# Reordering four engines around both halves of attend, with the FFN's centring made by a matrix, in a six-layer local-attention transformer

## The edit

TensorE's order within a quarter becomes: projections 0 and 1, transposes 1 and 0 of q, both halves of attend, the transposes of k, projections 2, 4 and 3, at j = 2 the first half of the FFN's up-projection, projection 5, the scores. The other engines' steps are put in another order too: among them ScalarE's exponentials stand at the start of the next quarter and VectorE's sums of them at the end of the same one, GpSimd's division at its end, the FFN's deviation in the next quarter, and VectorE's addition of the attention ahead of the guard. The rings' keys follow. A matrix `centre_w`, the identity less `mean_w`, takes the place of `mean_w` in the first FFN matmul, so that PSUM holds x less its mean, which ScalarE copies to `xc`; before, PSUM held the mean and VectorE subtracted it.

```diff
--- before.py
+++ after.py
@@ -141,9 +141,10 @@
 def a_ring_keys():
     keys = []
     for j in range(GT):
-        keys += [("qkv", j, 0), ("qkv", j, 1), ("att", j, 0), ("att", j, 1), ("qkv", j, 2), ("qkv", j, 4), ("qkv", j, 5), ("qkv", j, 3)]
+        keys += [("qkv", j, 0), ("qkv", j, 1), ("att", j, 0), ("att", j, 1), ("qkv", j, 2), ("qkv", j, 4), ("qkv", j, 3)]
         if j == 2:
             keys += [("up", j, c) for c in range(3)]
+        keys += [("qkv", j, 5)]
         if j == 3:
             keys += [("up", j, c) for c in range(3, 6)]
         if j == 3:
@@ -154,10 +155,10 @@
 def x_ring_keys():
     keys = []
     for j in range(GT):
-        keys += [("qkT", j, 0), ("qkT", j, 1)]
+        keys += [("qkT", j, 1), ("qkT", j, 0), ("qkT", j, 2)]
         if j == 0:
             keys += [("mean", j, 0)]
-        keys += [("qkT", j, 2), ("qkT", j, 3)]
+        keys += [("qkT", j, 3)]
         if j == 0:
             keys += [("var", j, 0)]
         keys += [("wo", j, 0)]
...
@@ -184,6 +185,7 @@
         mask_sb = sbuf(root, "mask_sb", [P, SEQ])
         mask_bf = sbuf(root, "mask_bf", [P, 8, SEQ], BF16)
         mean_w = sbuf(root, "mean_w", [P, P])
+        centre_w = sbuf(root, "centre_w", [P, P])
...
@@ -556,6 +558,7 @@
                                 dve.wait_ge(const_loaded, 80)
                                 tables(dve, 0)
                                 prepared(nc.vector.tensor_copy(ident_bf[:, :], ident_sb[:, :]))
+                                prepared(nc.vector.tensor_tensor(centre_w[:, :], ident_sb[:, :], mean_w[:, :], ALU.subtract))
...
@@ -708,7 +711,7 @@
                     b = a_ring.bank(("qkv", j, c))
                     w = slice(c * 512, (c + 1) * 512)
                     pe.wait_ge(a_free[b], a_ring.nth(("qkv", j, c), it) - 1)
-                    if c == 5 and runs(it, j, AT_LAG):
+                    if c == 3 and runs(it, j, AT_LAG):
                         pe.wait_ge(oT_high_done, n - AT_LAG + 1)
...
@@ -794,7 +797,7 @@
                     key = ("mean", 0, 0)
                     b = x_ring.bank(key)
                     pe.wait_ge(x_free[b], x_ring.nth(key, it) - 1)
-                    nc.tensor.matmul(psum[:, X0 + b, :], mean_w[:, :], group_of(it)[:, :, 0:SEQ], start=True,
+                    nc.tensor.matmul(psum[:, X0 + b, :], centre_w[:, :], group_of(it)[:, :, 0:SEQ], start=True,
                                      stop=True).then_inc(x_full[b], 1)
 
                 def mean_square(it):
@@ -839,35 +842,31 @@
                     for j in range(GT):
                         if runs(it, j, 0):
                             project(it, j, 0)
+                            project(it, j, 1)
                         if runs(it, j, QK_LAG):
+                            transpose_qk(it, j, 1)
                             transpose_qk(it, j, 0)
-                        if runs(it, j, 0):
-                            project(it, j, 1)
                         if runs(it, j, AT_LAG):
                             attend(it, j, 0)
+                            attend(it, j, 1)
                         if runs(it, j, QK_LAG):
-                            transpose_qk(it, j, 1)
-                        if runs(it, j, AT_LAG):
-                            attend(it, j, 1)
-                        if runs(it, j, 0):
-                            project(it, j, 2)
+                            transpose_qk(it, j, 2)
                         if j == 0 and has_ffn(it):
                             mean_x(it)
                         if runs(it, j, QK_LAG):
-                            transpose_qk(it, j, 2)
-                        if runs(it, j, 0):
-                            project(it, j, 4)
-                            project(it, j, 5)
-                        if runs(it, j, QK_LAG):
                             transpose_qk(it, j, 3)
                         if runs(it, j, 0):
+                            project(it, j, 2)
+                            project(it, j, 4)
                             project(it, j, 3)
                         if j == 2 and has_ffn(it):
                             ffn_up(it, j, 0)
+                        if runs(it, j, 0):
+                            project(it, j, 5)
+                        if runs(it, j, QK_LAG):
+                            score(it, j)
                         if j == 0 and has_ffn(it):
                             mean_square(it)
-                        if runs(it, j, QK_LAG):
-                            score(it, j)
                         if j == 3 and has_ffn(it):
                             ffn_up(it, j, 1)
                         if runs(it, j, AT_LAG):
...
@@ -970,7 +969,7 @@
                     nc.scalar.activation(rstd[:, :], lnv[:, :], ACT.Exp, scale=-0.5).then_inc(rstd_done, 1)
 
                 def exponentials(it, j):
-                    m = it * GT + j - QK_LAG
+                    m = it * GT + j - P_LAG
                     act.wait_ge(s_done, known(m + 1))
                     nc.scalar.activation(p_sb[:, :, :], s_sb[:, :, :], ACT.Exp).then_inc(exp_done, 1)
 
@@ -983,6 +982,12 @@
                                              bias=lp[0:w, PBG + c:PBG + c + 1]).then_inc(a_free[b], 1)
                     nc.scalar.preload_act_table_set(LN_EXP_SET)
 
+                def centre(it):
+                    key = ("mean", 0, 0)
+                    b = x_ring.bank(key)
+                    act.wait_ge(x_full[b], x_ring.nth(key, it))
+                    nc.scalar.copy(xc[:, :], psum[:, X0 + b, :]).then_inc(x_free[b], 1)
+
...
@@ -990,60 +995,62 @@
 
                 def turn(it):
                     for j in range(GT):
+                        if j == 1 and has_ffn(it):
+                            deviation(it)
+                        if j == 2 and has_ffn(it):
+                            normalized_high(it)
+                        if j == 1 and has_ffn(it):
+                            take_parameters(it)
+                        if runs(it, j, P_LAG):
+                            exponentials(it, j)
                         if runs(it, j, 0):
                             square(it, j, 0)
-                            next_shift(it, j)
                         if runs(it, j, 1):
                             norm_logs(it, j)
-                        if j == 2 and has_ffn(it):
-                            normalized_high(it)
+                        if runs(it, j, QK_LAG):
+                            take_qkT(it, j, 1)
                         if runs(it, j, 0):
                             square(it, j, 1)
                         if runs(it, j, QK_LAG):
                             take_qkT(it, j, 0)
                         if runs(it, j, 1):
                             guess_norms(it, j)
-                        if runs(it, j, QK_LAG):
-                            take_qkT(it, j, 1)
-                        if j == 0 and has_ffn(it):
-                            take_parameters(it)
                         if runs(it, j, AT_LAG):
                             take_oT(it, j, 1)
+                        if runs(it, j, QK_LAG):
+                            take_qkT(it, j, 2)
+                        if runs(it, j, AT_LAG):
+                            take_oT(it, j, 0)
+                        if j == 0 and has_ffn(it):
+                            centre(it)
+                            square_centred(it)
                         if runs(it, j, 0):
                             square(it, j, 2)
-                        if runs(it, j, AT_LAG):
-                            take_oT(it, j, 0)
-                        if runs(it, j, QK_LAG):
-                            take_qkT(it, j, 2)
-                        if j == 0 and has_ffn(it):
-                            square_centred(it)
+                            next_shift(it, j)
                         if runs(it, j, QK_LAG):
                             take_qkT(it, j, 3)
                         if runs(it, j, 0):
                             square(it, j, 3)
-                            values(it, j, 4)
-                        if j == 0 and has_ffn(it):
-                            log_variance(it)
                         if j == 1 and has_ffn(it):
                             normalized(it)
                         if runs(it, j, 0):
-                            values(it, j, 5)
-                        if j == 0 and has_ffn(it):
-                            deviation(it)
+                            values(it, j, 4)
                         if j == 2 and has_ffn(it):
                             gelus(it, j)
+                        if j == 0 and has_ffn(it):
+                            log_variance(it)
+                        if runs(it, j, 0):
+                            values(it, j, 5)
...
-                                        b = a_ring.bank(("qkv", 3, 3))
-                                        act.wait_ge(a_full[b], a_ring.nth(("qkv", 3, 3), it))
+                                        b = a_ring.bank(("qkv", 3, 5))
```

(52 more changed lines are left out.)

## The program it belongs to

```python
def attn_layer(x, Wqkv, qs, ksc, Wo):          # 16 heads of 64
    q, k, v = jnp.split(x @ Wqkv, 3, -1)       # each (b, h, 32, 64)
    q = l2norm(q) * qs
    k = l2norm(k) * ksc
    q = q * cos * scale + rotate_half(q) * sin * scale
    k = k * cos * inv + rotate_half(k) * sin * inv
    attn = softmax(mask(q @ k.T * 8.0), -1)
    return (attn @ v).reshape(b, n, INNER) @ Wo

def ffn_layer(x, g, bln, W1, b1, W2, b2):
    mu = x.mean(-1, keepdims=True)
    var = ((x - mu) ** 2).mean(-1, keepdims=True)
    xn = (x - mu) / jnp.sqrt(var + 1e-05) * g + bln
    a, gate = jnp.split(xn @ W1 + b1, 2, -1)
    return a * gelu(gate) @ W2 + b2

for i in range(6):
    x = attn_layer(shift_tokens(x), ...) + x
    x = ffn_layer(shift_tokens(x), ...) + x
```

## Where the time went without the edit

| | |
|---|---|
| median of 3 runs | 3245.58 us (3244.59 to 3245.92) |
| profiled execution, its own time | 3238.13 us |
| its span in the profile | 3236.4 us |
| TensorE matmul busy | 2997.3 us, 93% of the span |
| VectorE busy | 2569.5 us, 79% |
| GpSimd busy | 2338.9 us, 72% |
| ScalarE busy | 2012.0 us, 62% |
| mean granted clock of TensorE | 0.988 |

### Profiler output for the unedited kernel

How to read it: one execution, slowest core, us unless ns; L and a number is a source line. 1 busy time by engine, 2 the same in 40 slices (tenths; PEclk the granted TensorE clock), 3 DMA queues, 4 the chain that set the end, 5 groups by cost and what they waited for, 6 DMA issues and landing times. The chain is left out here.

```text
span 3236.4 us, 148899 instructions
## 1 busy us (share of the span) xinstructions
PE 2997.3 (93%) x61920; PEld 2321.1 (72%) x61920; DVE 2569.5 (79%) x4192; ACT 2012.0 (62%) x3915; POOL 2338.9 (72%) x2485
## 2 busy tenths in 40 slices
PE   8999799998999999999999999999999999999996
PEld 6777577776777777777777777776777777777774
DVE  6666788888888888888888888888888888888884
ACT  4444466665676666666666666666666666666663
POOL 2222597887887877878877878777788787787882
PEclk9999899999999999999999999999999999999998
DMA  3000000000000000000000000000000000000000
GB/s 115 0 0 0 20 8 4 3 3 3 10 29 3 3 3 3 10 29 3 3 3 3 10 29 3 4 3 3 23 16 3 4 3 3 12 3 3 3 3 28
DMA packets 9188, 33.95 MB, mean 10 GB/s; under 512 B 1310, under 2 KB 3100, under 8 KB 7708
## 3 DMA queue, kind: packets, MB, share of 16 engines
q1 hardware_dynamic: 8172, 24.23, 2.1%
q10 hardware_dynamic: 432, 0.26, 0.0%
HBM read 22.39 MB, written 2.10 MB: 8 GB/s over the span
## 5 line engine op out<-in xcount | busy, mean ns | idle before, releaser
L1097 POOL TENSOR_TENSOR rcos<-rcos,rsin 128x512 f32<-128x512 f32 x768 | 967.1, 1283 | 6.4 <-DVE rsin L1167 6.2
L1167 DVE TENSOR_TENSOR rcos<-psum,tab 128x512 f32<-128x512 f32 x768 | 530.6, 691 | 277.3 <-ACT sq L903 150.6
L1105 POOL TENSOR_TENSOR rcos<-rcos,rn 128x1024 f32<-128x1024 f32 x384 | 732.6, 1908 | 0.2
L903 ACT ACTIVATE sq<-psum 128x512 f32<-128x512 f32 x768 | 459.0, 598 | 376.2 <-PE psum L715 355.1
L713 PE MATMUL psum<-wqkv_hi,xs_hi 128*128 128x512 f32 x1152 | 544.1, 472 | 74.3 <-issue 50.6
L1167 DVE TENSOR_TENSOR rsin<-psum,tab 128x512 f32<-128x512 f32 x768 | 522.4, 680 | 0.0
L725 PE MATMUL psum<-ident_sb,rcos 128*128 128x128 f32 x3072 | 473.8, 277 | 1.2 <-DVE x L1209 0.6
L1174 DVE TENSOR_REDUCE ss<-sq 128x16 f32<-128x1024 f32 x384 | 464.2, 1209 | 0.0
L715 PE MATMUL psum<-wqkv_hi,xs_lo 128*128 128x512 f32 x1152 | 459.4, 399 | 0.0
L714 PE MATMUL psum<-wqkv_lo,xs_hi 128*128 128x512 f32 x1152 | 457.1, 397 | 0.0
L725 PEld LDWEIGHTS psum<-ident_sb,rcos 128*128 128x128 f32 x3072 | 369.6, 141 | 109.0 <-issue 29.9
(11 more groups left out here) (118 smaller groups left out, 5265.2 us busy)
## 6 DMA issues: line engine op xcount, KB each, us to landing
wqkv_sb<-wqkv_dram SPq DMA_DIRECT2D x6, 1536.0 KB, 6.6
wout_sb<-wout_dram SPq DMA_DIRECT2D x6, 512.0 KB, 4.2
out_dram<-xin SPq DMA_DIRECT2D x8, 256.0 KB, 2.0
w_sb<-w_dram SPq DMA_DIRECT2D x6, 341.0 KB, 7.0
xin<-xT_in_dram SPq DMA_DIRECT2D x1, 1792.0 KB, 9.8
w_raw<-wi_dram SPq DMA_DIRECT2D x5, 256.0 KB, 2.7
w_raw<-wo_dram SPq DMA_DIRECT2D x5, 256.0 KB, 3.0
w_sb<-w_dram SPq DMA_DIRECT2D x6, 128.0 KB
```

The lines of the kernel that those rows point to most:

```text
L903: nc.scalar.activation(sq[:, c, :], psum[:, b, :], ACT.Square).then_inc(sq_done, 1)
L1097: last = nc.gpsimd.tensor_tensor(c[:, :, own], c[:, :, own], s[:, :, other], ALU.add)
L1105: nc.gpsimd.tensor_tensor(t, t, rn[:, (j - 1) % 2, HEADS * qk:HEADS * (qk + 1)].unsqueeze(2).to_broadcast([P, HEADS, HD]), ALU.mult).then_ ...
L1167: last = nc.vector.tensor_tensor(dst.rearrange("p (h e) -> p h e", e=HD), src, tab[:, t:t + 1, :].to_broadcast([P, 8, HD]), ALU.mult)
```

## On the chip

Change in run time: -1.0%.

The new kernel takes 3212.18 us (median of 4 runs, 3208.8 to 3217.31) against 3245.09 us for the kernel before (4 runs, 3242.69 to 3245.92): 33 us less, a ratio of 0.990 with a 95% interval of 0.9885 to 0.9914. The profiled execution took 3214.28 us, with a span of 3212.5 us. The mean granted clock of TensorE is 0.972 in it, where it was 0.988.

The account below looks back on a forecast made before the run. The prediction took TensorE to bound the kernel. Fewer passes between kinds of matmul, less an estimated 0.05 to 0.1 us for entering attend, left 0.2 us in each of 192 tiles, 38 us off, so 3207 us, range 3165 to 3247.

Parts of the forecast that it names:

- TensorE bounds the loop, and its own time decides: In the steady loop TensorE sets the pace, busy 468.28 of 500 us, against 411.77 for VectorE, the next busiest.
- 0.2 us a tile, from fewer passes between kinds of matmul: On TensorE, passing less often between kinds of matmul saves 0.2 us a tile, 38 us over 192 tiles.
- 0.24 us for attend in a row: On TensorE, one transpose group no longer stands between the two halves of attend: 0.24 us less a tile.
- the same 0.24 back for the group of kT that follows attend: On TensorE, the transpose group for kT now comes after attend, which costs 0.24 us a tile.
- The 3 x 0.09 us for fewer entries into projections: On TensorE, two projections of a tile instead of five begin after something else than a projection: 0.27 us less.
- No new wait was in the sum: At attend on TensorE, the softmax products are ready earlier, so attend should not wait; no time was reckoned.
- The centring lies off the path: VectorE's centring, 0.688 us once in four tiles, goes; it is not on TensorE's path, and its replacement copy lands on the emptiest engine.
- VectorE late, TensorE waiting for banks, as the way to a slower kernel: VectorE's late rotary products hold TensorE's third and fourth projections: 0.5 us a tile, 96 us lost, about 3303 us; slower 0.16.

## Review

### Why the prediction held in its number and missed in several of its terms

A turn is four quarters (j = 0 to 3), one tile each, and attend is the 128 short matmuls that apply the softmax weights to v. The measured 3212 us lay 5 us above the predicted 3207 us and inside the range, and faster was right. That it came so near is luck. The new order gave about twice what was reckoned for it, 72 us in the 45 turns of the loop that hold an FFN against 38 us for the whole kernel, and half clock, which was not reckoned, took 51 us of it back.

- **TensorE bounds the loop, and its own time decides: held.** TensorE is the busiest engine in both profiles, 93% and 92% of the span. The 45 turns take 2658.0 us before and 2630.7 us now. The spans of the two traces differ by 23.9 us, the medians by 33 us.
- **"0.2 us a tile, from fewer passes between kinds of matmul": mis-sized.** From the first projection to the mask's matmuls a quarter at j = 1 went from 8.07 to 7.55 us, 0.52 us less. Over whole quarters, without idle time, it is 2.03 us a turn, 0.51 us a tile. The sum gave 0.24 us for attend in a row and took the same 0.24 back for the group of kT that follows attend. The first came: with both halves in a row and nothing else the old kernel took 7.80 us for the stretch, 0.27 less. The second did not: a group of four transposes between attend and a projection takes 0.41 us, where one between two projections takes 0.35. The 3 x 0.09 us for fewer entries into projections are there in the new kernel's rows, but the transposes, now in pairs, take 0.96 + 0.85 us instead of 0.94 + 0.70 and give 0.17 us of it back. With two projections put apart again in the new kernel the stretch took 7.57 us, so two of the three entries are worth nothing. A gain that was not in the sum is the last one: the mask's matmuls came 0.37 us after the last projection's pass, as they waited for ScalarE's copy of kT, which ended 0.06 us before them, and come after 0.23 us now that the last transposes stand four projections earlier.
- **No new wait was in the sum: missed.** Attend as 128 matmuls in a row pauses after its 103rd at j = 2, for 1.3 to 1.9 us in each turn. With attend in a row alone in the old kernel the pause appeared at the same matmul and the kernel was 3% slower (3356.25 us against 3257.4). Other idle time of TensorE shrank in the new kernel: the pause in the output projection at j = 1 went from 0.6 to 1.2 us down to 0.7 at most, that of 0.4 to 0.9 us in the FFN's second half went, and so did a wait of 0.46 us for ScalarE at j = 2. The pause at the start of the turn grew from 1.3 to 1.8 us. So all idle time grew only from 3.39 to 3.82 us a turn.
- **The clock was not in the sum: missed.** The mean granted clock fell from 0.988 to 0.972. In the old kernel 1 of 31 turns away from a change of layer had a stretch at the lower level of 1.2 GHz, in the new one 21 of 31, each 1.72 us longer than the ten that had none. Over the 45 turns TensorE spent 34.1 us at half clock before and 136.5 us now, and half of the difference, 51 us, is what it cost. The Trainium skill, "TensorE: Matmul & The Clock Gate", section "Part 1: The HAM clock gate (the "warmup" mystery)", gives the gate two states, 1.2 GHz when idle and 2.4 GHz when busy, and says that it runs free and does not start anew with the kernel. The trace agrees with the first, as the stretches were at 0.50, and fits the second, as the same pause was followed by one in some turns and by none in others.
- **The centring lies off the path: held for the whole time, not for the quarter.** With it back on VectorE the kernel took 3213.42 us, a mean turn of 58.41 us against 58.48. But at full clock the quarter at j = 0 was 0.33 us longer, as the mask's matmuls waited for ScalarE's copy of kT; fewer turns at half clock, 19 and not 21, hid it.
- **VectorE late, TensorE waiting for banks, as the way to a slower kernel: not in the new kernel, but real by another cause.** The new kernel shows no wait of the projections for VectorE's rotary products. With one group of transposes of q put between the halves of attend in it, VectorE waited for those transposes and not for the exponentials, the fourth projection waited 0.33 us for its bank at j = 1 and j = 3, and the gain was gone (ratio 0.9983).

The main cause of the measured outcome is thus that TensorE's turn at full clock fell from 58.51 to 56.92 us: 2.03 us less of matmuls and the steps between them, and 0.44 us more of idle time. Over 45 turns that is 72 us. Another 6 us come from the five turns at a change of layer, where attend waits 1.8 us for VectorE instead of 2.95. Half clock took 51 us back, which leaves the 27 us that the loops of the two traces differ by. The five turns at a change of layer hold half of these 27 us, since half clock took as much of them before (30.7 us in all five) as now.

Grouping TensorE's matmuls this way gains only with the others' orders: with the old orders of the other three engines it made the kernel 5.9% slower (3432.9 us against 3240.9), with TensorE idle for 6.28 us a turn, waiting for VectorE's centring and ScalarE's copy of kT besides the pauses. Which of the reordered steps of the other engines is the needed one was not tried singly, nor were all of them tried with TensorE's old order.

The pauses go with the delivery of instructions. The pause in attend stands at one and the same matmul of the instruction stream in five kernels with attend in a row, and at the same one, shorter by about a microsecond, when the transposes stand between the halves at j = 2 alone. In all eight traces every pause of over a quarter of a microsecond in attend at j = 2, in the output projection at j = 1 and in the FFN's second half ends 1.2 to 1.6 us after a packet of 16 KB on the instruction queue has landed, where one moment in ten would do so by chance. The old kernel has no pause in attend, and there this packet landed 1.59 to 2.31 us before the matmul in question. So a denser order comes to that matmul before its instructions are there. This rests on the times of the packets; no run changed the fetching itself. The Trainium skill, "Runtime: NRT & Kernel Launch", section "Instruction fetch mechanics", says that instructions are fetched in blocks of 16 KiB and that a taken branch to a page not at hand stops the engine until it is there. The trace agrees on the size (571 packets for 9.36 MB, 16.4 KB each), and the longest pause of the new kernel, 1.7 to 1.9 us, is at the loop's jump back; it ends 1.8 us after a packet has landed.

Open is why the clock falls behind one pause and not behind another. In the new kernel the pause in attend was followed by half clock in two turns of three, and the longer one at the start of the turn in 1 of 31. With the pause in attend cut to 0.5 us in the mean (0 to 1.2) most stretches moved to the start of the turn, 25 of 31 turns had one, and the kernel still gained (ratio 0.9792), by the shorter pause and not by the clock.

### What to carry to other kernels

Measure a regrouping of matmuls over the whole stretch and not at one border: what a projection's first matmul saved came back in the transposes. When one engine is over 90% busy, a denser order can end in idle time that no semaphore explains and in a lower clock, so count both by turn before and after, and look at when the packets of the instruction queue land. Add the turns up over the whole loop, as rare ones can hold much of the gain: here five of 45 held half. And an order of one engine is worth only what the others' orders allow: alone it can be the opposite of what it is in company.

### What the runs showed of the hardware that was not expected

- A pause of 0.8 to 2.3 us between two of 128 short matmuls that wait for no semaphore, at the same matmul in each turn and in five kernels that differ elsewhere; with 0.59 us of transposes between the halves it was 0 to 1.2 us. It ends 1.2 to 1.6 us after a 16 KB packet of instructions has landed.
- In the new kernel the pause of 1.3 to 1.9 us in attend was followed by half clock in two turns of three, at 1.72 us each, and the pause of 1.7 to 1.9 us at the start of the turn in 1 of 31; in the kernel before pauses of up to 1.6 us were followed by it in 1 turn of 31.
- Moving transposes and projections from three places to one changed TensorE's time by 0.02 us in 7.55.
